# Which engine evicts the transposed probabilities in the steps shared by two layers

### What is the reference?

```python
# layer 0
scores = jnp.einsum('bhqd,bhkd->bhqk', q, k)
attn = jax.nn.softmax(scores.astype(jnp.float32), axis=-1).astype(q.dtype)
out = jnp.einsum('bhqk,bhkd->bhqd', attn, v)
...
tidx, tw = _route(x, router_weight, e_bias)
...
# layer 1, for each window
attn = jax.nn.softmax(jnp.einsum('bqd,bkd->bqk', qw, kw), axis=-1)
wo = jnp.einsum('bqk,bkd->bqd', attn, vw)
...
x = x + s * g
```

### Which lines change?

Both evictions to ScalarE in sixteen steps.

Before, the even unit of a step was evicted by ScalarE and the odd one by VectorE. After, both are evicted by ScalarE in the steps 5 to 20 of each pass, and one by each engine in the others. The waits on TensorE follow from the same function. Two constants move up in the file, with unchanged values.

```diff
+PAIRS = NW * QUAD // 2
...
 def evac_on_act(u):
-    return u % 2 == 0
+    return u % 2 == 0 or LEAD // 2 <= u // 2 + LAG_T < LEAD // 2 + PAIRS
...
 STEPS = UNITS // 2
 LAG_T, LAG_O = 1, 2
+LEAD = 10
```

More of the change, by code:

```diff
@@ L30 @@
 NW = 8
-PAIRS = NW * QUAD // 2
 FF = 4 * HID
@@ L132, in bank @@
         return BR[self.uses.index((kind, i)) % len(BR)]
-LEAD = 10
 OCOL = QUAD * WIN
```

### Where does the old version spend its time?

How to read it: one execution, slowest core, us unless ns; L and a number is a source line. 1 busy time by engine, 2 the same in 40 slices (tenths; PEclk the granted TensorE clock), 3 DMA queues, 4 the chain that set the end, 5 groups by cost and what they waited for, 6 DMA issues and landing times. The chain is left out here.

```text
span 4076.9 us, 80234 instructions
## 1 busy us (share of the span) xinstructions
PE 3514.8 (86%) x29577; PEld 2328.5 (57%) x29577; DVE 2812.9 (69%) x6223; ACT 2067.0 (51%) x4689; POOL 1057.8 (26%) x1502
## 2 busy tenths in 40 slices
PE   3989889898898989889898898989889898898976
PEld 1556556565555656566566555656566565556644
DVE  4667666776767767666776767677666776767654
ACT  1555545464554545545455554545545455554532
POOL 4050411505023050410505023050420505024010
PEclk8999989999899999999999899999989999999986
DMA  2000000000000000000000000000000000000000
GB/s 59 6 6 2 1 10 1 9 2 4 7 1 9 2 9 2 1 10 1 9 2 4 7 1 9 2 9 2 1 10 1 9 2 2 8 1 6 1 3 3
DMA packets 32435, 24.07 MB, mean 6 GB/s; under 512 B 4512, under 2 KB 30944, under 8 KB 32000
## 3 DMA queue, kind: packets, MB, share of 16 engines
q1 hardware_dynamic: 32000, 18.33, 1.5%
HBM read 14.13 MB, written 4.19 MB: 4 GB/s over the span
## 5 line engine op out<-in xcount | busy, mean ns | idle before, releaser
L533 ACT ACTIVATE ATT<-PS,NMX 128x512 f32<-128x512 f32 x1024 | 694.0, 683 | 629.7 <-DVE NMX L754 626.7
L754 DVE TENSOR_REDUCE NMX<-PS 128x1 f32<-128x512 f32 x1024 | 653.0, 679 | 380.4 <-PE PS L989 379.8
L989 PE MATMUL PS<-QKT 64*128 64x512 f32 x2048 | 624.6, 690 | 163.6 <-issue 81.0
L996 PEld LDWEIGHTS PS<-ID,ATT 128*128 128x128 f32 x4096 | 458.7, 146 | 499.4 <-issue 471.8
L996 PE MATMUL PS<-ID,ATT 128*128 128x128 f32 x4096 | 599.1, 289 | 75.1 <-ACT CXT L521 72.1
L467 POOL COPY GSIL<-REC 128x512 f32<-128x512 f32 x128 | 78.4, 613 | 2227.3 <-DVE REC L751 2227.3
L1010 PE MATMUL PS<-ATT,VE 128*64 128x128 f32 x8192 | 571.8, 283 | 7.4 <-DVE CXT L746 7.4
L1010 PEld LDWEIGHTS PS<-ATT,VE 128*64 128x64 f32 x8192 | 453.7, 140 | 60.8 <-issue 52.5
L614 ACT ACTIVATE WATT<-WATT 128x512 f32<-128x512 f32 x256 | 161.5, 631 | 526.7 <-DVE WATT L859 400.4
L762 DVE COPY ATT<-PS 128x512 f32<-128x512 f32 x512 | 349.2, 682 | 44.7 <-PE PS L996 43.2
L989 PEld LDWEIGHTS PS<-QKT 64*128 64x128 f32 x2048 | 172.2, 199 | 332.1 <-issue 212.4
(11 more groups left out here) (196 smaller groups left out, 5805.2 us busy)
## 6 DMA issues: line engine op xcount, KB each, us to landing
X<-in_x SPq DMA_DIRECT2D x32, 256.0 KB, 3.0
out<-X1B SPq DMA_DIRECT2D x16, 256.0 KB, 2.3
WQKV<-in_wqkv SPq DMA_DIRECT2D x1, 768.0 KB, 4.4
WG<-in_wg_t SPq DMA_DIRECT2D x1, 576.0 KB, 5.9
WU<-in_wu_t SPq DMA_DIRECT2D x1, 576.0 KB, 6.9
WD<-in_wd_t SPq DMA_DIRECT2D x1, 576.0 KB, 8.0
WO<-in_wo_t SPq DMA_DIRECT2D x1, 512.0 KB, 5.2
W<-in_w SPq DMA_DIRECT2D x2, 256.0 KB, 3.3
```

The costliest lines, as they stand in the source:

```text
L533: act.activation(PR[:, u % NP, :], PS[:, plan.bank("scores", u), :], ACT.Exp, bias=NMX[:, u:u + 1], accum_out=SUM[:, u:u + 1]).then_inc(s. ...
L754: dv.tensor_reduce(NMX[:, u:u + 1], PS[:, plan.bank("scores", u), :], AX.X, ALU.max, negate=True).then_inc(s.neg_max, 1)
L989: pe.matmul(PS[:, banks[half], :], QKT[rows, g, j % 2, t * P:(t + 1) * P], QKT[rows, g, 2, :], start=True, stop=True).then_inc(s.s_psum, 1)
L996: last = pe.transpose(PS[:, bank, k * P:(k + 1) * P], PR[:, v % NP, k * P:(k + 1) * P], ID[:, :])
```

### What were the times without the change?

| | |
|---|---|
| time, median of 3 runs | 4072.6 us (4068.05 to 4076.78) |
| the profiled execution's own time / its span | 4078.93 us / 4076.9 us |
| TensorE matmul busy | 3514.8 us (86%) |
| VectorE busy | 2812.9 us (69%) |
| ScalarE busy | 2067.0 us (51%) |
| eviction on VectorE, L762 | 512 of 682 ns, 349.2 us |
| eviction on ScalarE, L541 | 512 of 594 ns, 303.7 us |
| granted TensorE clock, mean | 0.942 |

### What was predicted before the run?

TensorE was taken to pace ordinary steps, with copies counting only where VectorE is late. From a ceiling of 3.2 us a pass, roughly a third of the gain lost, 2 us a pass, 30 us in all, gave 4043 us, range 4018 to 4076.

### Did it help?

New time over old: 0.984, so faster.

The changed kernel takes 4004.89 us, median of four runs (4001.2 to 4008.51), against 4070.32 us for the kernel before beside it (4061.7 to 4076.78). The ratio is 0.984, 95% interval 0.9818 to 0.9863: 1.6% faster, 65 us, where 30 us had been forecast. The profiled execution has a span of 4005.8 us, and its mean granted TensorE clock is 0.958 instead of 0.942.

What follows compares the result with a forecast made beforehand.

Steps and rivals of the forecast that it cites:

- ordinary steps gain nothing: In ordinary steps TensorE sets the pace, maxima 4.60 us apart; taking a copy off VectorE only lengthens its wait for TensorE.
- ScalarE has room: Ahead of its second-layer exponential ScalarE waits 29.8 us in the stretch, enough for 16 x 0.594 = 9.5 us of copies.
- a third of the gain is lost: In late steps the extra copy on ScalarE delays the next exponential, losing roughly a third of the gain.
- TensorE's wait for the sum copy: TensorE's 4.8 us wait for ScalarE's spread-sum copy stays, its chain running through L1124, maximum, subtraction and exponential.
- the way to be slower: In four steps with sums, the second copy delays ScalarE's exponential and sum copy: 0.59 us each, 36 us, 4108 us; slower 0.15.
- the three late steps: Between the maxima at 1588.53 and 1604.19, three steps have 1.86 us excess; three copies, 2.05 us, win at most 1.86.
- two single late steps: Late steps before the maxima at 1551 and 1561 may give a copy each, 1.36 us a pass.
- its ceiling of 3.2 us: Most that all late steps could give: about 3.2 us a pass, 48 us in all; not all of it expected.

### Why was the prediction wrong?

The direction was right; the time, 4043 us with a range down to 4018, was not. The kernel became 65 us faster, and the main cause is the granted TensorE clock behind one wait. It lies in step 9, one of the sixteen steps of a pass in which the second layer's score tiles share the step with the first layer's attention. There VectorE came late, as step 8 also has routing and quantising pieces; TensorE waited 2.10 us for ScalarE's copy of the spread sums, which stands behind VectorE's subtraction; and behind that wait its clock fell from 2.4 to 1.2 GHz in 14 of 15 passes, with 3.2 us lost in most of them. The change, by the one eviction that it takes off VectorE in step 8, made the wait 1.51 us, and the fall remained in 3 passes. With the two evictions of step 8 alone on ScalarE the kernel took 4026.92 us beside 4065.13 us of the kernel before, the clock falling in one pass; with those of the other fifteen steps alone it took 4041.66 us, the wait still 2.10 us and the falls in 12 passes. With no eviction moved and the wait filled by a product that nobody reads it took 4032.58 us, with no fall behind this wait.

Point by point:

- That ordinary steps gain nothing, since TensorE paces them: right. They take 4.60 us before and after.
- That ScalarE has room, 29.8 us of waiting ahead of the second-layer exponential against 9.5 us of added evictions: right. The wait fell by 9.9 us.
- That a third of the gain is lost to a delayed exponential on ScalarE: not seen. None of the sixteen steps became longer on average by as much as 0.01 us, and TensorE's wait for the sum copy, said to stay, fell from 4.8 to 3.8 us in the one pass that was read. The same holds for the way to be slower, in which ScalarE would hold that copy back.
- That the three late steps around the routing of step 14 give up to 1.86 us a pass: they gave 0.97 us. That is what two waits of TensorE there lost: the one for VectorE's subtraction in step 15 went from 0.85 to 0.25 us, the one for the sum copy in step 17 from 1.00 to 0.62.
- That two single late steps give a copy each: the first gave at most 0.06 us, as the next step made its delay up already; the second, step 9, gave 0.59 us by its shorter wait alone.
- The sum: the steps in which VectorE is late gave 0.97 + 0.59 and 0.13 us for small change in the steps 7 and 20, 1.7 us a pass, 25 us in all. The prediction said 2 us and 30 us. That this is so near is luck: its ceiling of 3.2 us was too high, and the third that it took off for ScalarE was not lost there.

The step that failed is the one that made these copies the whole sum. It priced step 9 as one copy, with the clock held as it was, and held that TensorE's wait for the sum copy would stay. That left out the term of the clock: some 35 us in the steps 5 to 13 of the profiled executions (44.8 us less 15 x 0.65), which differ by 71.1 us. Of the rest, 25 us are the late steps, another 12.6 us lie at the ends and starts of passes, and some 2 us were lost outside the fifteen passes. The trace of before showed the term. In the pass that was read, step 9 was much the longest of the shared steps, its second-layer maximum and the next one 7.25 us apart, with VectorE then waiting 2.39 us for TensorE, and one of the four waits of TensorE for the sum copy was 2.1 us long:

```profile
1561.30 0.69 DVE L856 TENSOR_REDUCE MX<-PS 128x8 f32<-128x512 f32 x1
...
1568.55 0.69 DVE L856 TENSOR_REDUCE MX<-PS 128x8 f32<-128x512 f32 x1 [2.39 <-PE PS L1124]
```

```profile
PE PS L996 <- ACT CXT L521: 4.8, 4, 2.1
```

(The second fence, of the stretch from 1538 to 1621 us, shows who waited for whom: us in total, times, longest us.) The mean clock of the run stood at 0.942. There was bad luck in the pass that was read: its stretch showed a clock of 0.98, as the fall lasted 3.4 us in it and 6.8 us in most other passes.

What stays open: why the ends and starts of passes (from step 31 to step 4 of the next) became 12.6 us shorter. No eviction moved there, and their time at the lower clock fell from 232 to 167 us. They also became 8.3 us shorter with all evictions but those of step 8 moved, 4.3 us with none moved and the wait filled, and 1.5 us with those of step 8 alone. Each of these is read from one execution, and executions of the kernel before differ among themselves by 20 us, so it is not shown that the moved evictions did this. Half of what is left at the lower clock lies there: 167 of 336 us, against 20 us behind the wait of step 9.

### What carries over to other kernels?

Where TensorE sets the pace, look in the windows of several passes for stretches with a granted clock below 1.00, and at the wait in front of each. If the clock falls behind a wait, the wait costs itself and then the slower matmuls: here 0.59 us less wait a pass was worth 43.9 / 15 = 2.9 us in the two steps around it, five times as much. Here the wait of TensorE for ScalarE was shortened by taking one eviction off VectorE, two links up the chain, and that alone gave 38 us. Filling the wait with a product that nobody needs gave 33 us.

### What did the runs show of the hardware that was not expected?

With a wait of 2.10 us between two groups of transpositions the clock fell behind it in 14 of 15 passes of the kernel before and in 12 of 15 with the evictions of all steps but step 8 moved. With 1.51 us it fell in 3 of 15 passes (all sixteen steps moved) and in 1 (step 8 alone), with 1.20 us, the rest of the wait filled by a product, in none. At the lower clock the same sixteen products with V took 1.96 us instead of 1.07. The wait's length alone does not settle the fall: within one execution of the kernel before, with the same wait in every pass, it stayed out once, and lasted 3.4 us once, 10.2 us once and 6.8 us in the other twelve. What else decides it was not tried.

The Trainium skill, in "TensorE: Matmul & The Clock Gate", section "HAM oscillation — how this bites in real kernels", tells of clocks that fall because TensorE waits for DMA. Here the same thing is seen with no DMA in the chain, the 2.10 us being a wait for ScalarE and VectorE.
